# Decoder layer on Trainium2: the rows of the turned maxima are issued by ScalarE in place of SyncE

## The chip, the cores and the metric

The kernel runs on one core of one Trainium2 chip. The metric is the device time of one execution in microseconds. Before the change it is 1681.12 us, the median of 3 runs (1680.13 to 1684.79).

## What is computed

One decoder layer on `x` of 16 x 256 x 256 in float32, three residual blocks one after the other, each on a layer norm of the running x:

```
# self-attention: 16 heads of 16, elu+1 and rotary on q and k, plain softmax, then a 3-tap convolution of v
attn = softmax(einsum('bhnd,bhmd->bhnm', q, k) * scale); x = x + attn @ v + conv3(v)
# cross-attention: queries from the layer norm of x, keys and values are the two halves of ctx_2048
logits = einsum('bhqd,bhkd->bhqk', Q, Kh) + b + MASK * (1 - valid); x = x + softmax(logits) @ Vh
# mixture of experts: shared SwiGLU plus top 8 of 64 experts with room for 160 tokens each
x = x + shared(h) + sum_topk w * expert(h)
```

## The kernel before

The work runs in three blocks: attention (self and cross, with the routing of the tokens), the shared network, and the 64 experts. Only the first block has to do with the change. It treats 32 items: item i below 16 is the self-attention of batch row i, item 16 + b the cross-attention of row b, 16 heads each. Every engine runs its own copy of one loop over steps n, one head a step, 16 steps an item, and every task has a fixed lag in steps: engine by engine the code asks, in a fixed order, which tasks fall on step n. So each engine does its tasks in the written order, and semaphores keep the engines apart.

For a head, TensorE scores it once (`score`, L475) from qT and kT into PSUM; VectorE finds the negative row maxima (`nm`, L809). After each half of an item (8 heads) GpSimd splits the maxima into three bfloat16 parts (`split_max`), TensorE turns them (L489), and ScalarE copies the 24 rows to `nmT[g]` (L678, lag `MAX_COPY` = 11). `put_rows(i, g)` then moves them by three transfers of 4 KB into rows `TOP` to `TOP + 2` of qT, one transfer for each part (L422). Seventeen steps after the first scoring TensorE scores the head again with these rows in the product (`score_again`, L512; it waits for `rowed[g]` at each half's first head), so that ScalarE can take the exp (`again`, L657) without another shift; TensorE then sums the values (L527) and ScalarE copies the sums to oT (L682), which TensorE turns (L543).

The operands of an item come through DRAM. q and k are turned by TensorE and split in three bfloat16 parts: ScalarE makes the first (L664) and second (L668), VectorE the remainder (L922), GpSimd the third (L1021). SyncE writes the three parts from `stg` to `stk` (`write_part`, L397, at lags -16, -14 and -13 of the item's first score), and `read_parts` (L409, lags -11 and -10) reads them back, three transfers to qT and three to kT, and for a cross item one more of the mask's rows to kT (L414). `read_parts` begins when all three writes have landed (`stk_st`). `score` of head 0 waits until all have landed (`stacked`). There are three buffers each of qT and kT.

SyncE also loads the context (`load_ctx`), and for each cross item stores the token rows and their turned form (`store`, L434 and L437). Within a step SyncE's order is: `put_rows`, `read_parts`, `write_part`, `load_ctx`, `store`. With 16 steps an item, `put_rows` of a second half falls on the step of the third `write_part` of the item two further on, and comes ahead of it. In ScalarE's loop a step begins with the copy to nmT, then the oT copy, and other copies, and `again` comes last. The steps at which oT is copied are 12 (first half) and 4 (second half) modulo 16, those of the nmT copy 11 and 3.

Of the kernel before, what the change touches and what calls it, by code (L numbers as in the profile page):

```python
# [15 lines left out]
TOP = DATA + 3  # L16
# [24 lines left out]
def reach(eng, sem, value):  # L41

    if isinstance(value, int) and value <= 0:
        return
    eng.wait_ge(sem, value)
# [19 lines left out]
HALF_H = H // 2  # L65
# [11 lines left out]
def unit(n, lag, every, size):  # L77

    g = n - lag
    if g < 0 or g % every:  # L80
        return None
    i, u = divmod(g // every, size)
    return (i, u) if i < ITEMS else None


def at(n, lag, first, last):

    i, rest = divmod(n - lag, H)
    return i if rest == 0 and first <= i < last else None


def decoder_layer(nc, x, ctx_in, itok, w_qkv, b_qkv, w_lepe, b_lepe, xb, wg, sw, ew, cos_t,
# [8 lines left out]
    with stack:  # L101
# [3 lines left out]
        def sem(name):  # L105
            return stack.enter_context(nc.semaphore(name))
# [61 lines left out]
        qT = [asb(f"qT{i}", [W, H, N], BF16) for i in range(3)]  # L168
# [7 lines left out]
        nmT = [asb(f"nmT{g}", [3 * HALF_H, N], BF16) for g in range(2)]  # L176
# [40 lines left out]
        in_rows = sem("in_rows")  # L217
# [8 lines left out]
        def alone(eng):  # L226
# [7 lines left out]
        scored, max_found, split_chain, max_split, nm_turned, nm_copied, rescored, exp_done = (sem(n) for n in (  # L234
            "scored", "max_found", "split_chain", "max_split", "nm_turned", "nm_copied", "rescored", "exp_done"))
# [6 lines left out]
        rowed = [sem(f"rowed{g}") for g in range(2)]  # L242
# [85 lines left out]
        MAX_SPLIT, MAX_TURN, MAX_COPY = HALF_H, HALF_H + 2, HALF_H + 3  # L328
# [9 lines left out]
        def once(n, lags, first, last):  # L338

            for u, lag in enumerate(lags):  # L340
                i = at(n, lag, first, last)
                if i is not None:
                    yield i, u
# [17 lines left out]
        with nc.Block() as block:  # L361
            @block.sync
            def _(eng):
# [29 lines left out]
                def write_part(i, p):  # L393
                    eng.wait_ge((hi_made, mid_made, lo_made)[p], 2 * i + 2)
                    if i >= 2 and p == 0:
                        eng.wait_ge(stacked[(i - 2) % 3], stacked_count(i - 2))
                    eng.dma_start(stk[i % 2][WRITTEN[p]].rearrange("s r n -> r s n"), stg[:, p, :, :])\  # L397
                        .then_inc(stk_st[i % 2], 16)

                def read_parts(i, side):  # L400
                    if side == 0:
                        eng.wait_ge(stk_st[i % 2], 48 * (i // 2 + 1))
                        reach(eng, rescored, H * (i - 2))
                    dst = (qT, kT)[side][i % 3]
                    for c, two in enumerate((READ_Q, READ_K)[side]):
                        src = stk[i % 2][two].rearrange("x (d a) n -> d x (a n)", d=D)
                        if two.stop - two.start == 1:
                            src = src.to_broadcast([D, 2, H * N])
                        eng.dma_start(dst[c:DATA:3, :, :], src).then_inc(stacked[i % 3], 16)  # L409
                    if side == 1 and i >= B:  # L410
                        b = i - B
                        if b == 0:
                            eng.wait_ge(bias_copied, 1)
                        eng.dma_start(dst[BIAS:TOP, :, :], biasT[3 * b:3 * b + 3, :].unsqueeze(1).to_broadcast([3, H, N]))\  # L414
                            .then_inc(stacked[i % 3], 16)

                def put_rows(i, g):
                    eng.wait_ge(nm_copied, 2 * i + g + 1)
                    if i == 0 and g == 0:
                        eng.wait_ge(in_rows, 16 * 9)  # L420
                    for k in range(3):
                        eng.dma_start(qT[i % 3][TOP + k:TOP + k + 1, g * HALF_H:(g + 1) * HALF_H, :],  # L422
                                      nmT[g][k * HALF_H:(k + 1) * HALF_H, :]).then_inc(rowed[g], 16)

                def load_ctx(b):
                    if b >= 2:
                        eng.wait_ge(ctx_valued, b - 1)
                        eng.wait_ge(turned, 2 * (B + b - 2) + 1)
                    eng.dma_start(cx[b % 2][:], ctx_in[b].rearrange("(t p) c -> p t c", p=P)).then_inc(in_ctx[b % 2], 16)

                def store(b):
                    RD.wait(eng, "weights", b)
                    eng.wait_ge(row_normed, 2 * b + 2)
                    eng.dma_start(rows[b * N:(b + 1) * N, :].rearrange("(t p) c -> p t c", p=P), row[b % 2][:])\  # L434
                        .then_inc(rows_st[b % 2], 16)
                    RA.wait(eng, "x3T", b)
                    eng.dma_start(xt_dram[:, :, b * N:(b + 1) * N], x3T[b % 2][:]).then_inc(x3t_st[b % 2], 16)  # L437
# [1 line left out]
                load_ctx(0)  # L439
                load_ctx(1)  # L440
                for n in range(-LEAD, END):
                    if got := unit(n, MAX_COPY, HALF_H, 2):
                        put_rows(*got)
                    for i, side in once(n, READ_AT, 0, ITEMS):
                        read_parts(i, side)
                    for i, p in once(n, WRITE_AT, 0, ITEMS):
                        write_part(i, p)
                    if (i := at(n, VALUES + 2, B, ITEMS - 2)) is not None:
                        load_ctx(i - B + 2)
                    if n == H * B - 2:  # L450
                        eng.wait_ge(turned, 2 * B)
                        eng.wait_ge(v_full, B)
                        eng.dma_start(arena[:, 0:EW], sw).then_inc(in_sw, 16)
                    if (i := at(n, R_WEIGHTS + 1, B, ITEMS)) is not None:
                        store(i - B)
                        if i == ITEMS - 4:
                            for q in range(2):
                                eng.wait_ge(x3t_st[q], 16 * 2)
                            for q in range(2):
                                eng.dma_start(xc[q][:], xt_dram[:, :, q * CH:(q + 1) * CH]).then_inc(in_xc[q], 16)  # L460
# [188 lines left out]

            @block.scalar  # L650
            def _(eng):
                def again(i, h):
                    eng.wait_ge(rescored, H * i + h + 1)
                    reach(eng, summed, QUARTETS * i + h // G - 1)
                    if i == 0 and h == G:
                        eng.wait_ge(init_st, 48)
                    a.activation(ex[:, h % (2 * G), :], bank[2 + h % 2][:], ACT.Exp, scale=float(D) ** -0.5)\  # L657
                        .then_inc(exp_done, 1)
# [11 lines left out]
                for n in range(-LEAD, END):  # L670
                    if n == MASKS + 5:
                        eng.wait_ge(bias_turned, 1)
                        a.activation(biasT[:], yb16[0:3 * B, 0:N], ACT.Copy).then_inc(bias_copied, 1)
                    if half := unit(n, MAX_COPY, HALF_H, 2):
                        i, g = half
                        eng.wait_ge(nm_turned, 2 * i + g + 1)
                        reach(eng, rowed[g], 48 * i)
                        a.activation(nmT[g][:], yb16[0:3 * HALF_H, 0:N], ACT.Copy).then_inc(nm_copied, 1)  # L678
# [68 lines left out]
                    if got := unit(n, AGAIN, 1, H):  # L747
                        again(*got)
# [748 lines left out]
```

## Time and profile before

| | |
|---|---|
| median of 3 runs | 1681.12 us |
| profiled execution, its time | 1685.59 us |
| its span | 1683.9 us |
| TensorE busy over the span | 1524.3 us, 91% |
| VectorE | 855.9 us, 51% |
| ScalarE | 726.8 us, 43% |
| GpSimd | 892.3 us, 53% |
| transfers of `put_rows` | 192 of 4.0 KB, the first issued at 67.0, the last at 712.2 us |
| mean granted TensorE clock | 0.961 |

The busy shares are means over three blocks with different limits. The attention block takes about the first 730 us, of which the self-attention items fill up to about 370 us and the cross-attention items the rest; what the change is worth is to be read there. Engines are PE (TensorE), PEld (its weight loads), DVE (VectorE), ACT (ScalarE), POOL (GpSimd) and SP (SyncE); SPq rows are transfers that SyncE issues, and their durations are those of the issue, not of the transfer.

### The profile page before, as it was taken

What the parts mean: (1) busy time and instruction counts of PE and PEld (TensorE: products, weight loads), DVE (VectorE), ACT (ScalarE), POOL (GpSimd) and SP (SyncE); (2) the same over time, 40 slices, a digit from 0 to 9 for tenths busy, and PEclk for the clock granted to TensorE, in tenths of its full rate; (3) what the DMA queues carried; (4) which work ended last, traced back from release to release, by engine and by line L of the source; (5) the groups of instructions that cost most, each with busy time, mean ns of one, the idle gap of its engine ahead of it and who ended that gap; (6) DMA issues with size and microseconds to landing.
All of it is one profiled execution on the core that took longest, in us unless ns stands there. A gap on an engine that the chain in (4) does not pass through costs nothing. (4 is left out here: it accounts for less than half of the span.)

```text
span 1683.9 us, 33537 instructions
## 1 busy us (share of the span) xinstructions
PE 1524.3 (91%) x11794; PEld 1256.7 (75%) x11794; DVE 855.9 (51%) x1935; ACT 726.8 (43%) x1467; POOL 892.3 (53%) x1191
## 2 busy tenths in 40 slices
PE   4799999988967888849999879999999999999996
PEld 2466666655544555528888779999999999999996
DVE  4899999997968989845343211111111111111111
ACT  3488888787867777723233111111111111111111
POOL 4666666632356666667777424444444444444443
PEclk9999999998989989969999989999999999999999
DMA  6443334356566775421111057777777777777774
GB/s 204 120 119 116 113 115 117 107 151 213 168 144 150 182 174 145 120 95 32 37 50 38 26 171 246 252 255 258 250 257 258 253 255 252 249 254 254 252 245 136
DMA packets 107985, 287.66 MB, mean 171 GB/s; under 512 B 28356, under 2 KB 84868, under 8 KB 93412
## 3 DMA queue, kind: packets, MB, share of 16 engines
q1 hardware_dynamic: 81252, 262.51, 47.5%
q0 software_dynamic: 26624, 23.76, 8.4%
q8 instruction: 60, 0.98, 0.3%
q14 instruction: 49, 0.40, 0.1%
HBM read 234.90 MB, written 49.82 MB: 169 GB/s over the span
## 5 line engine op out<-in xcount | busy, mean ns | idle before, releaser
L1327 POOL DMA_INDIRECT out<-yse,idx x128 | 184.8, 1444 | 365.4 <-DVE yse L1430 327.4
L809 DVE TENSOR_REDUCE nm<-bank 128x2 f32<-128x512 f32 x512 | 345.9, 684 | 60.4 <-PE bank L475 57.4
L1439 DVE TENSOR_TENSOR gTe<-bank,sge 128x480 f32<-128x480 f32 x128 | 84.2, 658 | 573.3 <-ACT sge L1415 573.3
L657 ACT ACTIVATE ex<-bank 128x512 f32<-128x512 f32 x512 | 299.9, 594 | 104.6 <-PE bank L512 100.9
L475 PE MATMUL bank<-kT,qT 99*128 99x256 bf16 x1024 | 207.3, 286 | 56.9 <-DMA kT<-biasT 40.8
L1415 ACT ACTIVATE sge<-bank 128x480 f32<-128x480 f32 x128 | 73.0, 570 | 391.8 <-PE bank L1370 391.8
L1370 PE MATMUL bank<-xgT,ew 128*128 128x160 f32 x1536 | 223.1, 302 | 9.1 <-DMA ew<-in_ew 8.1
L1370 PEld LDWEIGHTS bank<-xgT,ew 128*128 128x128 f32 x1536 | 212.8, 192 | 13.6 <-issue 12.0
L1370 PE MATMUL bank<-xgT,arena 128*128 128x160 f32 x1536 | 219.4, 300 | 0.8 <-DMA arena<-in_ew 0.8
L512 PE MATMUL bank<-qT,kT 102*128 102x256 bf16 x1024 | 205.6, 284 | 7.1 <-DMA qT<-nmT 3.8
L1370 PEld LDWEIGHTS bank<-xgT,arena 128*128 128x128 f32 x1536 | 211.2, 190 | 1.1 <-issue 1.0
L475 PEld LDWEIGHTS bank<-kT,qT 99*128 99x128 bf16 x1024 | 83.7, 101 | 170.5 <-DVE nm L809 54.7
L347 POOL DMA_INDIRECT slot_tok<-tokens,slot_idx x128 | 131.3, 1026 | 67.0 <-issue 41.8
L347 POOL DMA_INDIRECT slot_tok<-late_row,late_now x128 | 132.4, 1034 | 50.1 <-issue 36.1
L1313 POOL DMA_INDIRECT xg<-rows,idx x128 | 119.4, 933 | 56.0 <-issue 38.7
L1145 PE MATMUL bank<-xs,w1s 128*128 128x512 f32 x576 | 134.5, 395 | 15.3 <-DVE w1s L1216 15.3
L527 PE MATMUL bank<-ex,va 128*32 128x256 f32 x2048 | 142.7, 398 | 0.5 <-ACT ex L657 0.5
L1145 PEld LDWEIGHTS bank<-xs,w1s 128*128 128x128 f32 x576 | 109.4, 191 | 38.0 <-issue 15.4
L512 PEld LDWEIGHTS bank<-qT,kT 102*128 102x128 bf16 x1024 | 102.2, 102 | 30.0 <-ACT ex L657 8.9
L1021 POOL TENSOR_TENSOR stg<-rem,stg 128x512 bf16<-128x512 f32 x64 | 74.3, 1161 | 74.4 <-ACT stg L668 74.2
L1384 PE MATMUL bank<-gTe,ew 128*128 128x160 f32 x768 | 110.9, 301 | 0.0
L1384 PE MATMUL bank<-gTe,arena 128*128 128x160 f32 x768 | 110.9, 301 | 0.0
(164 smaller groups left out, 2201.7 us busy)
## 6 DMA issues: line engine op xcount, KB each, us to landing
ew<-in_ew SPq DMA_DIRECT2D x32, 2304.0 KB, 8.6
arena<-in_ew SPq DMA_DIRECT2D x32, 2304.0 KB, 8.4
stk<-stg SPq DMA_DIRECT2D x96, 256.0 KB
qT<-stk SPq DMA_DIRECT2D x96, 256.0 KB
kT<-stk SPq DMA_DIRECT2D x96, 256.0 KB
cx<-in_ctx SPq DMA_DIRECT2D x16, 512.0 KB, 5.2
rows<-row SPq DMA_DIRECT2D x16, 320.0 KB
xt_dram<-xnT SPq DMA_DIRECT2D x16, 256.0 KB, 3.6
```

What stands on the lines that cost most here:

```text
L347: pl.indirect_dma_start(out=slot_tok, out_offset=bass.IndirectOffsetOnAxis(ap=index, axis=0), in_=token, in_offset=None, bounds_check=SLOT ...
L475: ins = pe.matmul(bank[h % 2][:, tt * N:(tt + 1) * N], qT[i % 3][0:TOP, h, tt * P:(tt + 1) * P], kT[i % 3][0:TOP, h, :], start=True, stop= ...
L512: ins = pe.matmul(bank[2 + h % 2][:, tt * N:(tt + 1) * N], kT[i % 3][0:W, h, tt * P:(tt + 1) * P], qT[i % 3][0:W, h, :], start=True, stop= ...
L527: ins = pe.matmul(ZB[32 * j:32 * j + VW, q % 2 * N:(q % 2 + 1) * N], va[i % VA][:, tt, h, :], ex[:, h % (2 * G), tt * N:(tt + 1) * N], sta ...
L657: a.activation(ex[:, h % (2 * G), :], bank[2 + h % 2][:], ACT.Exp, scale=float(D) ** -0.5)\
L809: v.tensor_reduce(nm[:, :, h], bank[h % 2][:].rearrange("p (t n) -> p t n", t=T), AX, ALU.max, negate=True).then_inc(max_found, 1)
L1145: ins = pe.matmul(bank[2 * (j % 2) + half][:], w1s[a_][:, k, f:f + P], xs[par][b_][:, k, :], start=(k == 0 and n == 0), stop=(k == K2 - 1 ...
L1313: pl.indirect_dma_start(out=xg[k][:, c, :], out_offset=None, in_=rows, in_offset=bass.IndirectOffsetOnAxis(ap=idx[k][:, c:c + 1].bitcast(U ...
L1327: pl.indirect_dma_start(out=y, out_offset=bass.IndirectOffsetOnAxis(ap=idx[k][:, c:c + 1].bitcast(U32), axis=0), in_=yse[par][:, c, :], in ...
L1370: ins = pe.matmul(bank[2 * half + side][:, j * CAP:(j + 1) * CAP], wa[:, k, f:f + P], xgT[par][:, k, :], start=(k == 0), stop=(k == K2 - 1))
L1384: ins = pe.matmul(bank[5 + c][:, 0:CAP], wb[:, j, c * P:(c + 1) * P], gTe[par][:, j * CAP:(j + 1) * CAP], start=(j == 0), stop=(j == FT - 1))
L1439: v.tensor_tensor(gTe[par][:, half * HALF:(half + 1) * HALF], bank[2 * half][:, 0:HALF], sge[half][:], ALU.mult).then_inc(e_gated, 1)
```

## The change

`put_rows` goes from SyncE's program to ScalarE's. In ScalarE's loop it stands at the start of the step after that of the copy (lag `MAX_COPY + 1`), ahead of that step's other tasks. The waits in it stay the same: for `nm_copied`, ScalarE's own copy, and the first time for the constant rows. The 192 transfers, their sizes and their semaphores are the same.

```diff
 @block.sync
-                def put_rows(i, g):
-                    eng.wait_ge(nm_copied, 2 * i + g + 1)
-                    if i == 0 and g == 0:
-                        eng.wait_ge(in_rows, 16 * 9)
-                    for k in range(3):
-                        eng.dma_start(qT[i % 3][TOP + k:TOP + k + 1, g * HALF_H:(g + 1) * HALF_H, :],
-                                      nmT[g][k * HALF_H:(k + 1) * HALF_H, :]).then_inc(rowed[g], 16)
...
                 for n in range(-LEAD, END):
-                    if got := unit(n, MAX_COPY, HALF_H, 2):
-                        put_rows(*got)
                     for i, side in once(n, READ_AT, 0, ITEMS):
 @block.scalar
+                def put_rows(i, g):
+                    (the same body)
...
+                    if half := unit(n, MAX_COPY + 1, HALF_H, 2):
+                        put_rows(*half)
                     if half := unit(n, MAX_COPY, HALF_H, 2):
                         i, g = half
                         eng.wait_ge(nm_turned, 2 * i + g + 1)
```

## Rows read from the trace of the kernel before

**Rows 1.** Windows of both stages: length, then busy us and instructions by engine, clock, DMA share, GB/s
```profile
130.00:330.00 200.00, 200.00 (x1710) 129.50 (x1709) 189.36 (x358) 162.36 (x315) 130.12 (x225) 1.00 0.38 112
...
490.00:690.00 200.00, 162.46 (x1514) 102.43 (x1515) 171.30 (x508) 146.00 (x291) 128.09 (x210) 0.90 0.67 163
```
**Rows 2.** Timeline of SyncE, self stage: start us, us, what; two items' second halves
```profile
222.21 1.98 SPq L422 DMA_DIRECT2D qT<-nmT  x3
...
243.26 1.98 SPq L422 DMA_DIRECT2D qT<-nmT  x3
```
**Rows 3.** Waits of 0 to 950 us: total us, times, longest us
```profile
ACT ex L657 <- PE bank L512: 100.9, 124, 6.6
...
PE bank L475 <- DMA kT<-biasT: 40.8, 15, 6.6
...
PE bank L512 <- DMA qT<-nmT: 3.8, 3, 2.3
```
**Rows 4.** Tile nmT: ns min/median/max of one issue, first and last start us
```profile
L422 SPq DMA_DIRECT2D qT<-nmT x192: 621/634/962, 67.0 to 712.2; - x192
```
**Rows 5.** Timeline of SyncE, cross stage, through parts of two items
```profile
590.90 1.92 SPq L437 DMA_DIRECT2D xt_dram<-xnT  x1
592.88 2.02 SPq L422 DMA_DIRECT2D qT<-nmT  x3
594.95 0.44 SPq L397 DMA_DIRECT2D stk<-stg  x1
597.18 1.86 SPq L409 DMA_DIRECT2D qT<-stk  x3
...
601.01 0.81 SPq L414 DMA_DIRECT2D kT<-biasT  x1
...
612.76 0.63 SPq L437 DMA_DIRECT2D xt_dram<-xnT  x1
614.03 2.02 SPq L422 DMA_DIRECT2D qT<-nmT  x3
616.10 0.44 SPq L397 DMA_DIRECT2D stk<-stg  x1
```
**Rows 6.** Timeline of all engines, 590 to 612 us; idle before in brackets
```profile
590.29 1.17 POOL L1021 TENSOR_TENSOR stg<-rem,stg 128x512 bf16<-128x512 f32 x1
...
600.17 0.36 ACT L678 ACTIVATE nmT<-bank 24x256 bf16<-24x256 bf16 x1
...
609.62 0.61 PE L475 MATMUL bank<-kT,qT 99*128 99x256 bf16 x2 [3.48 <-DMA kT<-biasT]
```
**Rows 7.** The same timeline, 612 to 619 us
```profile
611.90 1.14 POOL L1021 TENSOR_TENSOR stg<-rem,stg 128x512 bf16<-128x512 f32 x1 [1.73 <-ACT stg L668]
...
613.64 0.36 ACT L678 ACTIVATE nmT<-bank 24x256 bf16<-24x256 bf16 x1
```
**Rows 8.** Window of 614 to 616 us, columns as in the first group
```profile
614.00:616.00 2.00, 2.00 (x18) 0.67 (x15) 1.07 (x4) 0.70 (x3) 1.27 (x2) 0.50 0.65 210
```
**Rows 9.** Timeline of all engines around an nmT copy of the self stage
```profile
253.60 0.36 ACT L678 ACTIVATE nmT<-bank 24x256 bf16<-24x256 bf16 x1
...
253.87 0.60 ACT L664 ACTIVATE stg<-bank 128x512 bf16<-128x512 f32 x1
...
253.99 2.06 SPq L422 DMA_DIRECT2D qT<-nmT  x3
...
254.37 0.59 ACT L657 ACTIVATE ex<-bank 128x512 f32<-128x512 f32 x1
...
255.34 0.60 ACT L682 ACTIVATE oT<-bank 128x512 f32<-128x512 f32 x1 [0.38 <-PE bank L527]
...
255.86 0.60 ACT L657 ACTIVATE ex<-bank 128x512 f32<-128x512 f32 x1
...
256.54 0.60 PE L543 MATMUL bank<-ident,oT 128*128 128x128 f32 x4
...
257.20 0.38 PE L512 MATMUL bank<-qT,kT 102*128 102x256 bf16 x2
```

More of the change, by code:

```diff
@@ L651, in _ @@
             def _(eng):
+                def put_rows(i, g):
+                    eng.wait_ge(nm_copied, 2 * i + g + 1)
+                    if i == 0 and g == 0:
+                        eng.wait_ge(in_rows, 16 * 9)
+                    for k in range(3):
+                        eng.dma_start(qT[i % 3][TOP + k:TOP + k + 1, g * HALF_H:(g + 1) * HALF_H, :],
+                                      nmT[g][k * HALF_H:(k + 1) * HALF_H, :]).then_inc(rowed[g], 16)
                 def again(i, h):
```

## The prediction

> **What bounds the kernel now.** I read the stretches of the span first, then the table of waits, then single items in the timeline. The change touches only the first block, the attention part, of some 730 of the 1683.9 us; the shared network and the experts after it issue nothing of `put_rows`. That part has two stages. In the self-attention stage (items 0 to 15) TensorE is busy all of the 200 us looked at, VectorE 189.4 and ScalarE 162.4, at full clock [rows 1]. An item takes 243.26 - 222.21 = 21.05 us [rows 2]. So ScalarE works 0.812 x 21.05 = 17.1 us an item and has 3.95 us free. In the cross-attention stage (items 16 to 31) TensorE is busy only 162.5 of 200 us, VectorE 171.3, ScalarE 146.0, and the clock is 0.90 [rows 1]. The table of waits says why: TensorE stood 40.8 us in 15 waits, up to 6.6 us each, for the transfer that fills kT, which is the last of the seven with which `read_parts` loads an item's operands; for the rows that this change moves it stood 3.8 us in 3 waits [rows 3]. The rows themselves are thus hardly late. The question is what their issue does to its neighbours on the queue.
>
> **What SyncE's order costs.** One `put_rows` is three transfers at a median of 634 ns of issue [rows 4]; with gaps 2.0 us on SyncE [rows 5]. Its second half in each item stands directly ahead of the third `write_part`, and `read_parts` waits for that write to land. In the timeline: SyncE ends the xt_dram store at 590.90 + 1.92 = 592.82, issues the rows at 592.88, the write only at 594.95, and the reads from 597.18, 1.8 us after the write's issue has ended. The last read is issued until 601.82 [rows 5], and TensorE's first score of the item starts at 609.62, after 3.48 us of standing [rows 6]. That is a chain from write to score, and the 2 us of the rows lie in it.
>
> **What goes from it.** Without the rows, the write could be issued when SyncE is free and GpSimd's third part is made. At 590 the part is ready at 590.29 + 1.17 = 591.46 [rows 6], so SyncE sets it: 592.88 in place of 594.95, 2.1 us earlier. In the next item the part is ready at 613.04 [rows 7] and SyncE is free at 612.76 + 0.63 = 613.39, but the rows waited for ScalarE's copy of 613.64 to 614.00 and the write went at 616.10 [rows 5, 7]: 2.7 us. That is the upper end. The lower end comes from the transfers: the write would then stand behind the two stores of 320 and 256 KB, and the DMA engines are 0.65 busy from 614 to 616 [rows 8], that is until about 614 + 1.3 = 615.3 if that work is dense. The write's data would start there and not at about 616.2: 0.9 us. I take 1.7, near the middle, since a share of 0.65 is neither a full queue nor an idle one.
>
> The gain can't be more than the standing that it removes. 15 x 1.7 = 25.5; a few of the 15 stalls are shorter than 1.7 us (the mean is 40.8 / 15 = 2.7, the longest 6.6), so I take 23. At 0.9 it would be 13, at 2.7 at most about 32. In the self-attention stage the same chain is not on the path (TensorE never idle), so nothing is gained there. Shorter stalls may also bring clock back (1.00 where TensorE is never idle, 0.90 in the stage with stalls [rows 1]); I leave that in the range, worth up to 5 us.
>
> **What ScalarE pays.** No transfer is issued by ScalarE in this trace, so the price is bounded: 64 calls, each three issues. Zero is the lower end, if an issue costs a sequencer little. The nearest row is SyncE's 634 ns, 2.0 us a call [rows 4, 5], 4.06 us an item: just above the 3.95 us that ScalarE has free. So everything hangs on how much runs beneath. In program order the call stands behind the `again` of the step before. The copy is 253.60 to 253.96, and behind it in ScalarE's queue are the stg copy and one exp, which end at 254.96 [rows 9]. If ScalarE's engine goes on with what is queued while its sequencer issues from 254.0 to 256.05, the bubble is 1.1 us, and the oT copy starts at about 256.05 in place of 255.34: 0.7 late. It ends at 256.65 where TensorE turns it at 256.54, so 0.1 us of standing; the exp after it ends at 257.16 in place of 256.46, and TensorE overwrites its bank at 257.20 [rows 9]: just in time. The other call of the item has 1.5 us of work queued behind its copy (two layer-norm instructions at step 3) and is followed by ScalarE's waits for TensorE. I charge 0.3 us an item: 16 x 0.3 = 5 us in the self-attention stage. Upper end: the issues start only when that exp has ended, at 254.96; they end at 257.0, oT is ready at 257.6 and TensorE stands 1.1 us, with a later echo up to 1.5 us: 18 to 24 us in the stage. In the cross stage the calls fall where TensorE stands for kT anyway a few steps later, and neither call comes between an item's first score (step 0), the second part's copy (step 1) and the third write; what it delays is made good in what is left of the stall. I charge 0.2 x 15 = 3 us there.
>
> The added wait on `nm_copied` holds ScalarE's sequencer until its own copy is written; behind it wait oT, exp and all later ScalarE work, and for these TensorE. The copy was queued a step before, so the wait itself ends with the 0.36 us copy. The rows reach qT about when they did, a step of 21.05 / 16 = 1.3 us later at worst: their reader is six steps (7.9 us) behind the copy, against 2.0 of issue and about 1.8 of landing.
>
> **The sum.** 23 - 3 - 5 = 15 us. The profiled execution has 1683.9 us of span in 1685.59 us, so 1671 for it; against the median of 1681.12 that is 1666 us.
>
> The Trainium skill, "DMA: Bandwidth & Descriptors", section "Issuing engines are not separate DMA queues", has all transfers end on the same 16 DMA engines, so that another issuer saves only sequencer time, "usually small relative to the DMA itself". By it the sum would be near 0; here the saved sequencer time is 2.07 us ahead of a transfer that lands in 1.8 [rows 5], so I keep the sum and give the rule a rival.
>
> **Rivals.**
> A, ScalarE's queue becomes the pace (slower). If its issues overlap nothing, ScalarE has 17.1 + 4.06 = 21.2 us of work in an item of 21.05. It costs 18 to 24 us in the self stage and takes half of the cross gain (ScalarE 146.0 of 200 [rows 1], plus 4 of each 20 us: 0.93). 24 + 3 - 12 = +12 or so: 1690 to 1696. It decides for slower once a call holds more than about 1.2 us beyond what is queued. For it: the free time is just the size of the issue. Against: an exp has over a microsecond of leeway nearly everywhere else.
> B, the landing doesn't follow the issue: the write lands behind the stores, or the reads are held by transfer rate (from 601.82 to 609.62, 7.8 us, no issue is running). Gain under 0.5 us an item, 7 - 8 = -1: 1680 to 1683.
> C, both issuers block each other. The first-half rows are copied at 600.17 [rows 6], and SyncE issues reads from 597.18 to 601.82. If one issue at a time is possible, the three issues push the last reads back by up to 1.9 us, which eats the 1.7: 15 x 0.2 + 8 = +5 to +10: about 1686. The Trainium skill, "Perfetto Trace Analysis", section "DMA Instruction — HWDGE (DVE, Sync)", has such a lock on the descriptor generator; no row before has ScalarE issuing beside SyncE.
>
> **How the numbers follow.** The forecast (8 to 30 us less) 0.55, its own range 1651 to 1673; A 0.17; B 0.13; C 0.10; 0.05 for an end beyond. The range runs from 1650 (32 of gain, nothing paid) to 1692, which takes in C and most of A. 0.3% is 5 us, about what a measurement of this kernel can tell from no change. Faster: the forecast and a part of B and C, 0.62; same: 0.14; slower: A, a part of C, 0.24.
>
> **What would show it.** After: ScalarE's queue shows 192 issues near 0.63 us; SyncE's third write follows the xt_dram store by under 0.5 us; the wait of TensorE for kT falls from 40.8 to about 18 us; an item of the self stage stays at 21.05 + 0.3 us, ScalarE's gap after the copy near 1 us. Wrong if the self item grows over 0.8 us (A), if the write leaves earlier but the reads don't (B), or if read issues grow beyond 0.62 us where ScalarE issues (C).

## The result and the profile after

The change makes the kernel slower: 1690.76 us, the median of 20 runs (1686.33 to 1698.65), against 1685.77 of the kernel before in 20 runs (1678.54 to 1693.85). The ratio is 1.0038, 95% interval 1.0024 to 1.0051, some 6.4 us (4.0 to 8.6) at 1681; the two medians differ by 5.0. The forecast was 15 us less. The profiled execution has a span of 1685.5 us, against 1683.9 before.

First the table of waits of the kernel after, 0 to 950 us (total us, times, longest us), the rows that answer to [rows 3] among them. Line numbers are 10 less for TensorE and 2 less for the exp, since lines have moved: L465 is `score`, L502 `score_again`, L533 the turn of oT, L655 the exp.

```profile
ACT oT L682 <- issue: 74.1, 57, 1.9
...
ACT ex L655 <- PE bank L502: 62.0, 84, 4.4
...
PE bank L533 <- ACT oT L682: 19.7, 32, 1.4
...
PE bank L502 <- DMA qT<-nmT: 11.7, 5, 4.7
```

TensorE's 40.8 us for kT [rows 3] are gone from the head of this list. In the stretch of the cross stage from 385 to 700 us, TensorE's waits are now:

```profile
PE bank L465 <- DVE nm L809: 15.1, 25, 1.6
PE bank L533 <- ACT oT L682: 13.2, 16, 1.4
PE bank L502 <- DMA qT<-nmT: 11.7, 5, 4.7
PE bank L502 <- ACT ex L655: 6.9, 9, 1.8
PE bank L465 <- DMA kT<-biasT: 4.0, 5, 1.4
```

The same stretch of the kernel before had 39.5 us for kT and 9.9 for all else:

```profile
PE bank L475 <- DMA kT<-biasT: 39.5, 14, 6.6
PE bank L475 <- DVE nm L809: 5.5, 18, 0.6
PE bank L512 <- DMA qT<-nmT: 2.5, 2, 2.3
```

So 35 us of one wait were removed and some 38 us of others have come. Of these, 28 us hang on ScalarE, directly (13.2 for oT, 5.2 more for the exp) or through the rows that it issues (9.2 more); 9.6 more are waits for VectorE's maxima, which also grow where ScalarE issues nothing (e1 below). Three transfers issued in a row are called a burst here. ScalarE's own wait for "issue" ahead of oT, 74.1 us in 57 of 64 calls, 1.3 us each, is that burst.

The tile nmT of the kernel after (ns min/median/max, first and last start), for [rows 4]:

```profile
L647 ACTq DMA_DIRECT2D qT<-nmT x192: 627/627/1242, 66.9 to 715.5; - x192
```

SyncE's chain became shorter, as forecast. Its timeline in the cross stage, after, for [rows 5]:

```profile
614.67 3.27 SPq L397 DMA_DIRECT2D stk<-stg  x2
618.04 0.42 SPq L426 DMA_DIRECT2D rows<-row  x1
618.51 0.62 SPq L429 DMA_DIRECT2D xt_dram<-xnT  x1
620.27 0.36 SPq L397 DMA_DIRECT2D stk<-stg  x1
622.59 1.84 SPq L409 DMA_DIRECT2D qT<-stk  x3
624.48 1.87 SPq L409 DMA_DIRECT2D kT<-stk  x3
626.39 0.80 SPq L414 DMA_DIRECT2D kT<-biasT  x1
```

The rows no longer stand between the xt_dram store and the third write; the write now waits for its data instead: the store ends at 618.51 + 0.62 = 619.13, GpSimd's third part is ready at 620.25, and the write goes at 620.27. The reads start 3.5 us after the store's end, where before it was 4.9 (613.39 to 618.30).

ScalarE is where the time went. Timeline of the kernel after around a first half's copy in the self stage, for [rows 9]; the "[...]" is idle time before:

```profile
259.37 0.36 ACT L678 ACTIVATE nmT<-bank 24x256 bf16<-24x256 bf16 x1
...
259.64 0.60 ACT L662 ACTIVATE stg<-bank 128x512 bf16<-128x512 f32 x1
...
259.66 0.38 PE L502 MATMUL bank<-qT,kT 102*128 102x256 bf16 x2
...
260.08 0.63 ACTq L647 DMA_DIRECT2D qT<-nmT  x1
260.13 0.59 ACT L655 ACTIVATE ex<-bank 128x512 f32<-128x512 f32 x1
...
260.75 1.28 ACTq L647 DMA_DIRECT2D qT<-nmT  x2
...
262.13 0.60 ACT L682 ACTIVATE oT<-bank 128x512 f32<-128x512 f32 x1 [1.41 <-issue]
...
262.78 0.66 PE L533 MATMUL bank<-ident,oT 128*128 128x128 f32 x4 [0.32 <-ACT oT L682]
```

The first issue does not start when the copy is written (259.73) but at 260.08. In the program's order the exp of that step stands ahead of the call, and the exp waits for TensorE's second scoring of its head, which ends at 259.66 + 0.38 = 260.04. Only that exp runs beneath the burst, which ends at 262.03; the oT copy starts 0.1 us later, 1.41 us after the exp has ended. I call such a gap a bubble.

The second half of a self item looks otherwise. Two layer-norm instructions (L716) and an exp stand ahead of its call:

```profile
270.22 0.36 ACT L678 ACTIVATE nmT<-bank 24x256 bf16<-24x256 bf16 x1
...
270.61 0.63 ACTq L647 DMA_DIRECT2D qT<-nmT  x1
270.98 0.58 ACT L716 ACTIVATE xn<-X,shift,rstd 128x256 f32<-128x256 f32 x1
...
271.47 0.57 ACT L655 ACTIVATE ex<-bank 128x512 f32<-128x512 f32 x1
...
272.65 0.60 ACT L682 ACTIVATE oT<-bank 128x512 f32<-128x512 f32 x1 [0.62 <-issue]
```

Here the first issue starts 0.03 us after the copy is written (270.58), and two instructions that stand ahead of it start only later, beneath the burst. The bubble is 0.62 us. In the cross stage the second half's call has only an exp beneath it, also starts 0.03 us after the copy is written, and the bubble is 1.60 us:

```profile
599.97 0.36 ACT L678 ACTIVATE nmT<-bank 24x256 bf16<-24x256 bf16 x1
...
600.24 0.57 ACT L655 ACTIVATE ex<-bank 128x512 f32<-128x512 f32 x1
600.36 1.95 ACTq L647 DMA_DIRECT2D qT<-nmT  x3
...
602.41 0.60 ACT L682 ACTIVATE oT<-bank 128x512 f32<-128x512 f32 x1 [1.60 <-issue]
```

The windows after, for [rows 1]:

```profile
130.00:330.00 200.00, 196.44 (x1675) 126.18 (x1676) 181.87 (x350) 154.90 (x306) 127.64 (x218) 1.00 0.37 109
...
490.00:690.00 200.00, 167.55 (x1600) 104.20 (x1596) 184.49 (x534) 148.55 (x305) 133.44 (x216) 0.94 0.65 166
```

In the self stage all engines do less in 200 us than before; the nmT copies of two successive first halves are now 281 - 259.4 = 21.6 us apart (before 21.05). In the cross stage they do more: more instructions of TensorE in the same time and a clock of 0.94 in place of 0.90. The attention block's last addition to x starts at 733.39 us, before at 727.45: 5.9 us later. The spans of these two executions differ by 1.6 us only, so the blocks behind took 4.3 us less in the later one; one execution of each doesn't say why, and the sizes below go by the ratios.

### The profile page after: what moved, and what is told of

Same layout as the page of the kernel before. It is cut to its first block and busy times, and to the rows that moved or that the text cites. A ratio compares the mean times of both kernels' runs of the same rounds, so it can differ in the third digit from the quotient of the medians.

```text
span 1685.5 us, 33537 instructions
## 1 busy us (share of the span) xinstructions
PE 1523.0 (90%) x11794; PEld 1250.9 (74%) x11794; DVE 861.6 (51%) x1935; ACT 718.0 (43%) x1467; POOL 896.6 (53%) x1191
## 5 line engine op out<-in xcount | busy, mean ns | idle before, releaser
L655 ACT ACTIVATE ex<-bank 128x512 f32<-128x512 f32 x512 | 300.3, 602 | 62.9 <-PE bank L502 62.0
L465 PE MATMUL bank<-kT,qT 99*128 99x256 bf16 x1024 | 201.2, 279 | 26.6 <-DVE nm L809 18.9
L502 PE MATMUL bank<-qT,kT 102*128 102x256 bf16 x1024 | 199.7, 277 | 24.4 <-ACT ex L655 12.3
L465 PEld LDWEIGHTS bank<-kT,qT 99*128 99x128 bf16 x1024 | 83.5, 100 | 136.3 <-DVE nm L809 62.4
L1145 PE MATMUL bank<-xs,w1s 128*128 128x512 f32 x576 | 133.5, 392 | 15.3 <-DVE w1s L1216 15.3
L502 PEld LDWEIGHTS bank<-qT,kT 102*128 102x128 bf16 x1024 | 97.1, 99 | 50.8 <-ACT ex L655 22.5
```

Source lines behind the costliest of these rows:

```text
L465: ins = pe.matmul(bank[h % 2][:, tt * N:(tt + 1) * N], qT[i % 3][0:TOP, h, tt * P:(tt + 1) * P], kT[i % 3][0:TOP, h, :], start=True, stop= ...
L502: ins = pe.matmul(bank[2 + h % 2][:, tt * N:(tt + 1) * N], kT[i % 3][0:W, h, tt * P:(tt + 1) * P], qT[i % 3][0:W, h, :], start=True, stop= ...
L1145: ins = pe.matmul(bank[2 * (j % 2) + half][:], w1s[a_][:, k, f:f + P], xs[par][b_][:, k, :], start=(k == 0 and n == 0), stop=(k == K2 - 1 ...
```

## The experiments

Each ran together with the kernel before on the same chip, in three sittings: e1 to e4 (median of the kernel before 1676.41 us), e5 to e8 (1675.31) and e9 to e12 (1676.91); the change itself was measured in another (1685.77). Ratios are to the kernel before of the same sitting, with the 95% interval.

| kernel | ratio | interval | us, at 1681 |
|---|---|---|---|
| the change | 1.0038 | 1.0024 to 1.0051 | +6.4 |
| e1, SyncE issues behind the write | 0.9909 | 0.9885 to 0.9933 | -15.3 |
| e2, ScalarE for cross items alone | 1.0015 | 0.9997 to 1.0032 | +2.5 |
| e3, ScalarE for self items alone | 1.0057 | 1.0032 to 1.0082 | +9.6 |
| e4, one issue a step | 0.9973 | 0.9952 to 0.9993 | -4.5 |
| e5, unused transfers into DRAM (315 ns) | 1.0018 | 1.0002 to 1.0035 | +3.0 |
| e6, the wait alone | 1.0012 | 0.9990 to 1.0033 | +2.0 |
| e7, e1 with e5's transfers | 0.9929 | 0.9908 to 0.9950 | -11.9 |
| e8, ScalarE for second halves alone | 0.9977 | 0.9960 to 0.9994 | -3.9 |
| e9, ScalarE for first halves alone | 1.0068 | 1.0046 to 1.0091 | +11.4 |
| e10, unused transfers into SBUF (628 ns) | 1.0161 | 1.0143 to 1.0179 | +27.1 |
| e11, e1 with e10's transfers | 1.0078 | 1.0051 to 1.0105 | +13.1 |
| e12, e1 with the stores later too | 0.9912 | 0.9895 to 0.9930 | -14.8 |

**The gain on SyncE's queue, without ScalarE.** The kernel before with two calls exchanged:

```diff
-                    if got := unit(n, MAX_COPY, HALF_H, 2):
-                        put_rows(*got)
                     for i, side in once(n, READ_AT, 0, ITEMS):
                         read_parts(i, side)
                     for i, p in once(n, WRITE_AT, 0, ITEMS):
                         write_part(i, p)
+                    if got := unit(n, MAX_COPY, HALF_H, 2):
+                        put_rows(*got)
```

> SyncE issues the rows as before the change, but within a step behind write_part instead of ahead of it. Theory (the change gains what it was forecast to on SyncE's queue in the cross stage, and loses it again on ScalarE's): TensorE's waits for kT fall clearly below the 40.8 us of before (to 10 to 25), nothing is paid on ScalarE, self items stay at 21.05 us, and the kernel is 10 to 20 us faster than before. Rival 1 (the landing of the write does not follow its issue, or the standing moves to VectorE): within 4 us of before. Rival 2 (the loss is on the transfers' side): no faster than the changed kernel.

It is 15.3 us faster (11 to 19), at a median of 1660.28 us beside 1676.41. TensorE's waits from 385 to 700 us of e1:

```profile
PE bank L475 <- DVE nm L809: 21.9, 44, 1.2
PE bank L475 <- DMA kT<-biasT: 14.1, 6, 3.6
PE bank L512 <- DMA qT<-nmT: 4.9, 4, 1.8
PE bank L512 <- ACT ex L657: 1.2, 3, 0.5
```

The waits for kT fall from 39.5 to 14.1 us, and no wait for oT appears. The 39.5 are high for this order: e3, e5, e6 and e9 have the same order on SyncE in the cross stage, and their waits for kT are 31.7, 28.8, 27.0 and 29.2 us. Part of the gain is taken by VectorE's maxima (5.5 us before in this stretch, now 21.9): it looks like the next limit. The self items are as before. So a gain on SyncE's queue is real, and it did not need ScalarE.

**Which stage loses.** ScalarE issues only the rows of one stage, SyncE the others in their old place:

```diff
 @block.sync
-                    if got := unit(n, MAX_COPY, HALF_H, 2):
+                    if (got := unit(n, MAX_COPY, HALF_H, 2)) and not (got[0] >= B):
                         put_rows(*got)
 @block.scalar
-                    if half := unit(n, MAX_COPY + 1, HALF_H, 2):
+                    if (half := unit(n, MAX_COPY + 1, HALF_H, 2)) and half[0] >= B:
                         put_rows(*half)
```

> ScalarE issues the rows of the cross items alone, SyncE those of the self items. Theory: the self stage keeps its 21.05 us an item, the cross stage is that of the changed kernel. As the changed kernel loses about 8 us in the self stage by its trace, this one should be 6 to 10 us faster than the changed kernel, that is 0 to 4 us faster than before. Rival (both stages lose alike, or the loss is one of the blocks behind the attention): it lies halfway between the two or with the changed kernel.

> ScalarE issues the rows of the self items alone, SyncE those of the cross items. Theory: self items take 21.6 us (plus 8 us over the stage), the cross stage is that of before with its 40 us of waits for kT; 8 to 10 us slower than before. Rival (the self stage's loss only shifts the start of the cross stage, which waits anyway): within 3 us of before.

e3 has `< B` in both places. It is 9.6 us slower, with self items of 21.6 us. e2 keeps 21.05 and is 2.5 us slower with an interval that includes no change. Since e1 shows what the gain is worth alone, 15.3, ScalarE's price in the cross stage would be about 2.5 + 15.3 = 18 us, and 9.6 in the self stage: 27 together. That sum takes for granted that the gain is the same where ScalarE issues. The change itself gives less by the same reckoning: 6.4 + 15.3 = 22, of which 12 in the cross stage. e2 and e3 together lose 12.1 us where the change loses 6.4 (4.0 to 8.6).

**One issue a step.** ScalarE issues the first of the three at step 12, the second at 13, the third at 14 (and 4, 5, 6). `put_rows` takes the number of the transfer here, and waits for the copy only at the first:

```diff
-                    if half := unit(n, MAX_COPY + 1, HALF_H, 2):
-                        put_rows(*half)
+                    for k in range(3):
+                        if half := unit(n, MAX_COPY + 1 + k, HALF_H, 2):
+                            put_rows(*half, k)
```

> As the changed kernel, but ScalarE issues one of the three transfers at each of the steps 12, 13 and 14 instead of three at 12. Theory (the cost is the 1.1 to 1.6 us bubble of a burst of three, beneath which only one or two queued instructions run): with 0.63 us at a time, about one exp, the bubble goes, self items return to about 21.1 us, the oT waits nearly vanish, and the kernel is 12 to 25 us faster than the changed one, 8 to 20 faster than before. Rival (the cost is ScalarE's time as such, 4 us an item wherever it stands): within 4 us of the changed kernel. Second rival (the rows come too late): waits of TensorE for qT from nmT appear and it is slower.

It is 4.5 us faster than before and 0.0065 of a ratio, 11 us, faster than the change. The timeline of e4 in the self stage shows why:

```profile
274.83 0.66 ACTq L648 DMA_DIRECT2D qT<-nmT  x1
274.88 0.59 ACT L656 ACTIVATE ex<-bank 128x512 f32<-128x512 f32 x1
275.86 0.60 ACT L684 ACTIVATE oT<-bank 128x512 f32<-128x512 f32 x1 [0.39 <-PE bank L517]
276.37 0.60 ACT L656 ACTIVATE ex<-bank 128x512 f32<-128x512 f32 x1
276.38 0.63 ACTq L648 DMA_DIRECT2D qT<-nmT  x1
```

Each issue lies beneath one exp, oT waits for TensorE again and not for the issue, and self items are back at 21.05 us. So in the self stage it is not ScalarE's time as such that was lost: the same 192 issues are there. The first rival falls. It was expected to be 8 to 20 us faster than before, and is 10.8 us behind e1: in the cross stage a price is left. The second rival holds in part: TensorE now waits for the rows, which are issued two steps later (cross stage, e4):

```profile
PE bank L465 <- DVE nm L811: 18.5, 38, 1.2
PE bank L502 <- DMA qT<-nmT: 16.1, 11, 5.7
PE bank L465 <- DMA kT<-biasT: 7.2, 4, 2.3
```

**The price by itself.** ScalarE issues three more transfers of nmT to an unused place while SyncE moves the rows; the copy to nmT waits for them like for the rows, and ScalarE's program waits for the last of them at its end:

```diff
 @block.scalar
+                    if half := unit(n, MAX_COPY + 1, HALF_H, 2):
+                        i, g = half
+                        eng.wait_ge(nm_copied, 2 * i + g + 1)
+                        for k in range(3):
+                            eng.dma_start(junk[g][k:k + 1, :, :], nmT[g][k * HALF_H:(k + 1) * HALF_H, :]).then_inc(junked[g], 16)
                     if half := unit(n, MAX_COPY, HALF_H, 2):
                         i, g = half
+                        reach(eng, junked[g], 48 * i)
```

> The kernel before, with SyncE issuing the rows as ever; ScalarE in addition issues three transfers of the same 4 KB to unused DRAM, at the place where the changed kernel issues the rows. It measures ScalarE's cost alone, nothing is taken from SyncE. Theory: self items 21.6 us (8 to 9 us over the stage), and part of the cross cost, since TensorE's standing for kT still covers some: 9 to 16 us slower than before. Rival (the changed kernel is slow for what it does to the rows, not for the issues): within 4 us of before.

This missed, and the trace says why: each issue into DRAM takes half the time of one of the rows. The tile junk of e5:

```profile
L680 ACTq DMA_DIRECT2D junk<-nmT x192: 269/315/1572, 65.6 to 703.9; - x192
```

A burst of 3 x 0.315 = 0.95 us lies nearly all beneath the one exp, the self items stay at 21.05, and 3.0 us are paid. The wait without the issues:

```diff
 @block.scalar
+                    if half := unit(n, MAX_COPY + 1, HALF_H, 2):
+                        i, g = half
+                        eng.wait_ge(nm_copied, 2 * i + g + 1)
```

> The kernel before; ScalarE in addition waits for its own nmT copy where the changed kernel does, and issues nothing. Theory (the wait ends with the copy, a step of work earlier): self items 21.0 us, within 3 us of before. Rival (the wait empties ScalarE's queue and is what costs): self items 21.3 us or more, 5 to 9 us slower.

It costs 2.0 us, at an interval of -1.7 to 5.5 that includes none. With e1 the transfers into DRAM:

> SyncE issues the rows behind write_part (measured alone at a ratio of 0.991, 15 us less than before) and ScalarE issues the three transfers to unused DRAM. If the changed kernel is the sum of a gain on SyncE's queue and a price on ScalarE's, this one has both: 15 us of gain and 20 to 25 of price, 3 to 12 us slower than before, that is within 5 us of the changed kernel's 1.0038. If the price is only that of the self stage (9 us), it is 4 to 8 us faster than before.

It is 11.9 us faster, which neither expectation had: gain 15.3, price 3.4. Then the same with a target like the rows' own, `junk = asb("junk", [6, HALF_H, N], BF16)` in SBUF:

> As e5_dummy_issues, but the unused target is a tile in SBUF with the form of the rows' target (one partition, 8 x 256), so that each issue should take the rows' 627 ns and not the 315 of those into DRAM. Theory (ScalarE pays by the burst's length beyond the one instruction beneath it): self items 21.6 us, 8 to 14 us slower than before, where 315 ns gave 3. Rival (an issue on ScalarE is cheap whatever its length, and the loss is in moving the rows): 0 to 4 us slower, as with DRAM.

27.1 us slower. The tile junk of e10, whose issues now take what the rows' take:

```profile
L680 ACTq DMA_DIRECT2D junk<-nmT x192: 627/628/1533, 67.0 to 729.4; - x192
```

And ScalarE's timeline of e10 in the self stage, where the bubble is back:

```profile
260.65 0.63 ACTq L680 DMA_DIRECT2D junk<-nmT  x1
260.70 0.59 ACT L659 ACTIVATE ex<-bank 128x512 f32<-128x512 f32 x1
261.31 1.40 ACTq L680 DMA_DIRECT2D junk<-nmT  x2
262.81 0.60 ACT L690 ACTIVATE oT<-bank 128x512 f32<-128x512 f32 x1 [1.52 <-issue]
```

It was 13 us worse than the upper end expected. The self items take 21.8 us, and the price is paid in the cross stage too, although SyncE's chain leaves TensorE standing there for 22.9 us. No burst (e6), one of 0.95 us (e5) and one of 1.95 us cost 2.0, 3.0 and 27.1 us: the price is not in proportion to the issue time.

Not all of the 27.1 is ScalarE's bubble. In e10 SyncE and ScalarE issue at the same time, and SyncE's issues become longer: the rows' issues have a median of 666 ns against 634, and the issue of the third write, which follows them, takes 0.68 us in the median item of the cross stage where it took 0.44:

```profile
L424 SPq DMA_DIRECT2D qT<-nmT x192: 623/666/1523, 66.9 to 730.1; - x192
...
592.64 0.76 SPq L399 DMA_DIRECT2D stk<-stg  x1
```

Both stand in the chain for which TensorE waits. When ScalarE alone moves the rows, no second burst runs beside it. And on top of e1:

> SyncE issues the rows behind write_part, and ScalarE issues three transfers of the rows' form into an unused SBUF tile. Gain and price of the changed kernel together, without moving the rows. Theory: -15 and +20 to +25, so 2 to 10 us slower than before, near the changed kernel. Rival (only the self stage's 9 us are paid by issues): 4 to 8 us faster than before.

It is 13.1 us slower (8.6 to 17.7), above the 2 to 10 expected, and 28.4 above e1. With transfers added, the price is thus 27 to 28 us, whether SyncE's chain is long (e10) or short (e11). Gain and price would give 27 - 15 = +12; the change itself has +6.4 (4.0 to 8.6). The rest of some 6 us is not settled. That e10 and e11 double the transfers, and that their issues lengthen each other, speaks for the lower price in the change, 22.

**Which half.** As e2, with `[1] == 1` or `[1] == 0` for `[0] >= B`:

> ScalarE issues the rows of second halves (step 4 of 16), SyncE those of first halves (step 12) in its old order. Theory: the gain on SyncE's queue hangs on the second half alone, and the dear call is that of the first half, whose burst stands ahead of an oT copy that TensorE turns one step later (the second half's is turned two steps later): self items 21.05 us, TensorE's waits for oT near zero, 6 to 14 us faster than before. Rival (each call costs the same): half of the price, 2 to 4 us faster than before. Second rival: the rows' calls cost evenly and the gain is smaller than thought: no faster than before.

> ScalarE issues the rows of first halves (step 12 of 16, one step ahead of TensorE's turn of oT), SyncE those of second halves, ahead of write_part as ever. No gain on the chain is to be had, the dear burst is paid: self items 21.6 us as in the changed kernel, waits of TensorE for oT in both stages, 8 to 15 us slower than before. Rival (the price is split evenly over both calls): self items 21.3 us, 4 to 6 us slower. Second rival (no price but that of the self stage's ordering): within 3 us.

e9: 11.4 us slower, self items 21.6, waits for oT of 21.5 us in 32 times over the block. e8: 3.9 us faster, self items 21.05, no wait for oT among TensorE's; but TensorE waits 10.1 us for exps. If its gain is e1's 15.3 (its waits for kT are 14.0 us, e1's 14.1), its price is 11.4 as well. Together the two halves lose 7.5 us, near the change's 6.4, at a price of 23. The expectation for e8 was right for the self stage, where the whole price is the first half's, one step ahead of the turn of oT. It was wrong for the cross stage: there the second half's burst costs 11 us, and the first half's only what e9 has beyond the self stage's 9.6, about 2.

**Further along the chain.** e1 with `store` at `R_WEIGHTS + 2` in place of `+ 1`:

> As e1_sync_after_write, and the stores of the token rows and of xt_dram go one step later, so that they stand behind the third write too. If the chain from the third write to the item's first score still binds (14 us of waits for kT are left in e1), another 1.1 us of issue and the stores' transfers leave it: 2 to 6 us faster than e1, ratio to before 0.987 to 0.990. Rival (VectorE and TensorE bind now): as e1, 0.991.

It is at 0.9912, as e1: its rival's time holds. In the trace 10.8 us of waits for kT and 18.8 for the maxima are left. No kernel of the study is clearly faster than e1, which beats both the kernel before and the change.

## Why the prediction was wrong

- **What bounds each stage:** right. TensorE's standing for kT was the stall of the cross stage, and the rows themselves were not late.
- **The gain from SyncE's order:** the mechanism was right, the size 23 against 15.3 (11 to 19), inside the ends of 13 and 32. The waits for kT fell by 36 us with the change, more than the 23 forecast (4.0 us are left where about 18 were forecast), and VectorE's maxima took part of it back: the forecast put no next limit behind the stall. The third write was to follow the store by under 0.5 us; in the item shown it follows by 1.14, since it waits for GpSimd.
- **What ScalarE pays:** this is the step that failed. It stood at 5 us for the self stage and 3 for the cross stage. Measured are 9.6 (e3) and 12 to 18, together 22 to 27.
  - In the self stage the mechanism was right and the size wrong. "If ScalarE's engine goes on with what is queued while its sequencer issues from 254.0" came true in its first part: queued instructions did run on beneath the issues (270.98 and 271.47). But the sequencer did not come to the call when the copy was written. It came 0.35 us later, when the product for the exp ahead of the call was done (260.04). The bubble is 1.41 and not 1.1 us, the oT copy 1.0 us late and not 0.7 (262.13 - 259.37 against 255.34 - 253.60), and an item 0.55 to 0.6 us longer and not 0.3.
  - In the cross stage "what it delays is made good in what is left of the stall" failed. It was made good in part only: the change has 4.0 us of waits for kT left where e1 has 14.1, so some 10 us were made good, but 28 us of waits for ScalarE's work and rows came. In e10, where the stall was not removed, the waits for kT are 4 to 9 us shorter than in the runs with the same order on SyncE (27.0 to 31.7), against new ones of 13.8 us for oT and 8.5 for exps. The forecast also counted the same stall as removed in the gain and as cover in the price, but e10 pays as much with the stall in place, so this alone does not explain the price. Why a stall of this size covers so little is not shown. How much of the 11.7 us for the rows comes from issuing them a step later was not tested either.
- **Issue and engine:** the Trainium skill, "Advanced Engine Details and Errata", section "Sequencer Loop", has other engine instructions read and queued while the sequencer executes a control instruction. In this trace the instructions that stood ahead of the call and were ready ran on beneath the burst. If an issue is counted as such an instruction, the one behind it could have run beneath too; but it started before the burst's end in none of the 64 calls, and 0.1 us after it in 61. Here the measurement decides.
- **The wait on `nm_copied`:** as forecast, no clear cost: 2.0 us in e6, with none inside the interval.
- **Rivals:** A came true in direction. Its condition, a call that holds more than about 1.2 us beyond what is queued, was met by the 1.41 and 1.60 us bubbles; its time of 1690 to 1696 is some 3 us or more above 1681 + 6.4 = 1687.4, and its 18 to 24 us in the self stage stand against 9.6. Its picture of issues that overlap nothing was wrong: e4 has the same issues in number and loses nothing in the self stage. B falls: the reads did come earlier (3.5 us behind the store's end, before 4.9), and e1 is faster. C, both issuers blocking each other, is not decided by the change, whose medians stayed as they were (627 ns on ScalarE, 588 and 592 ns for the reads on SyncE against 591 and 592 before), as its bursts mostly fell beside the reads and not among them. Where both do issue at once (e10), SyncE's issues grow from 634 to 666 ns, and the write's behind them from 0.44 to 0.68 us. C's sum, 15 x 0.2 + 8, gives 11 as written, and 5 only if the 3 is a gain.
- **Sequencer time as the gain:** the Trainium skill, "DMA: Bandwidth & Descriptors", section "Issuing engines are not separate DMA queues", says that issuing from several engines only saves the sequencer's time, "usually small relative to the DMA itself". Here that time was not small: moving 2 us of it behind the write gave 15 us (e1), and putting it into ScalarE's program cost 22 or more.

## What to carry to other kernels

An issue takes the time of the engine that makes it. Before moving a transfer to a computing engine, set the issue time of a burst against the instructions that stand ahead of it and are ready to run beneath it, ask what those ahead still wait for, and ask who needs the next result within a step. Do not count a stall elsewhere as cover before a run shows it: here it made good only a part. When a transfer stands in another's way on a queue, try first to exchange the two on the same queue.

## What the runs showed of the hardware

- The issue of a 4 KB transfer of eight rows from SBUF took a median of 627 ns into one partition of SBUF (the change) and 315 ns into DRAM (e5), both on ScalarE's queue; on SyncE's the first took 634.
- A transfer in ScalarE's program started while instructions ahead of it, whose inputs were ready, had not: issued at 270.61, with instructions ahead starting at 270.98 and 271.47. Where the exp ahead waited for TensorE, the issue started 0.04 us after TensorE's product had ended (260.04 and 260.08).
- The instruction behind a burst started 0.1 us after the last issue's end in 61 of 64 calls of the change, and before it in none.
- With ScalarE and SyncE issuing at once (e10), SyncE's issues of the rows took 666 ns in place of 634.
- The granted clock of the cross stage, between 490 and 690 us, was 0.90 of the full clock in the kernel before, with 162.5 us of TensorE busy, and 0.94 after the change, with 167.6.
